# Two conditioned attention layers on one core: the opening of batch 0 rearranged

## What was changed

Newton for batch 0 runs on VectorE; x tiles 2 and 3 are normalised there, 0 and 1 on ScalarE. ScalarE permutes weights and biases. TensorE computes the q and k bias columns directly, in place of a row that is then turned. Group 0's constant k rows are set by VectorE ahead of the statistics. The mask row is made by GpSimd in all batches. Group 0's k copies and its c rows are issued by ScalarE. Of the 24 maxima ahead of step 0, 20 remain, with c turned behind the 17th; the other four are spread over steps 0 to 3. V's bias and weight split and the columns of step 0 move from ahead of the maxima into step 0; the condition's products into steps 2 and 3. Filler matmuls (`keep_busy`) go to TensorE.

```diff
+        START_MAXIMA = HG * TT + 4
+        def maxima_at(b, k, place):
+            left = max(0, TT * LEAD - START_MAXIMA - k) if b == 0 else 0
+            more = 1 if left > 0 and place == TT - 1 else 0
+            n = M_COUNT * b + TT * (LEAD + k) + place - left
+            return [(i // M_COUNT, i % M_COUNT // TT, i % TT) for i in range(n, n + 1 + more) if i < B * M_COUNT]
 # sync: fill_group
-                    sp.wait_ge(stack_set, 3 * g + 3)
+                    if g == 0:
+                        sp.wait_ge(k_rows_set, 2)
+                        sp.wait_ge(q_rows_set, 1)
+                    else:
+                        sp.wait_ge(stack_set, 3 * g)
                     sp.wait_ge(S["mrow_lo"], 1)
...
+                    if at_start and g == 0 and i == 1:
+                        continue
...
-            shift_rows(0, 0)
 # gpsimd (mask_row(b + 1) too, after step 5 of each batch but the last)
+            pool.wait_ge(zero_set, 3)
+            stack_rows(0)
-            piece("ls_next", 0, 0)
             pool.wait_ge(S["newton_next"], NEWTON)
-            stack_rows(0)
+            pool.wait_ge(z_dve, 2)
+            mask_row(0)
 # scalar
+            act.wait_ge(ones_set, 1)
+            act.activation(warm[:, :], three_halves[:, :], ACT.Copy)
...
             for w in (Q0, K0):
                 weight_hi(w)
             piece("z_next", 0, 0)
-            piece("z_next", 1, 0)
...
+            piece("qk", 1, 0)
+            for r, src in ((0, qk_hi), (2, qk_hi), (1, qk_lo), (3, qk_lo)):
+                act.wait_ge(S["qk_hi" if src is qk_hi else "qk_lo"], 2)
+                act.dma_start(ks[0][DH * r:DH * r + DH, :, :].bitcast(F32), src[0:64, 1, 0, :].bitcast(F32))\
+                   .then_inc(fill[0], 16)
+            piece("qk", 2, 0)
...
+            for r, (src, ready) in enumerate(((crow_hi, "c_hi"), (crow_lo, "c_lo"))):
+                act.wait_ge(S[ready], 1)
+                dst = qs[0][ROW_MAX + r:ROW_MAX + r + 1, :, :]
+                act.dma_start(dst.bitcast(F32).rearrange("a h (t p) -> a (h t) p", p=P), src[:, :].bitcast(F32))\
+                   .then_inc(c_in[0], 16)
 # vector
+            dve.memset(ks[0][ROW_MASK:ROW_MAX, :, :].bitcast(F32), 0.0).then_inc(k_rows_set, 1)
+            dve.memset(ks[0][ROW_MAX:ROWS_SHIFTED, :, :].bitcast(F32), 1.0).then_inc(k_rows_set, 1)
...
+            newton_fused(dve, "next", "newton_next", 0)
+            dve.wait_ge(S["newton_next"], NEWTON)
+            for i in (2, 3):
+                dve.tensor_scalar(x_in[:, i, :], x_in[:, i, :], ln["next"]["y"][:, i:i + 1],
+                                  ln["next"]["shift"][:, i:i + 1], ALU.mult, ALU.add).then_inc(z_dve, 1)
...
+            def first_values(place):        # called in step 0, after the maximum of each place
+                if place == 0:
+                    split_bias(slice(0, D), brow[:, 2, :], y_ps[0][0:1, D:2 * D], 2)
+                elif place == 1:
+                    weight_lo(V0)
+                elif place == 2:
...
-            for h in range(LEAD):
-                for t in range(TT):
-                    maximum(0, h, t)
-                if h == HG:
+            for i in range(START_MAXIMA):
+                maximum(0, i // TT, i % TT)
+                if i == HG * TT:
                     piece("c", 0, 0)
 # tensor
+            def keep_busy(bank, count):
+                for _ in range(count):
+                    pe.matmul(bank[:, :], ones_two[:, :], ones_two[:, :].unsqueeze(1).broadcast_to([P, TT, P]),
+                              start=True, stop=True)
-                    for i in range(W_BANKS):
-                        free[i] = (S["m_red"], at("m_red", b, TT * LEAD + 1))
...
+            pe.wait_ge(ones_set, 3)
+            keep_busy(s_ps[0], 8)
             pe.wait_ge(ident_set, 2)
...
+            keep_busy(s_ps[0], 4)
             piece("zt", 0, 0)
             piece("zt", 1, 0)
...
+            keep_busy(s_ps[0], 6)
             pe.wait_ge(w_lo_set, 4)
...
+            for i in range(START_MAXIMA):
+                maxima_scores(0, i // TT, i % TT)
+                keep_busy(s_ps[0], 1)
+                if i == HG * TT:
                     piece("c", 0, 0)
```

More of the change, by code:

```diff
@@ L27 @@
 ROWS_SHIFTED = 98
+MASK_STEP = 5
+CONDITION_STEP = 2
 PLACES = {
@@ L145, in film_seq_kernel @@
         three_halves = sb("three_halves", [P, TT])
+        warm = sb("warm", [P, TT])
         ln = {n: dict(stats=sb(f"stats_{n}", [P, TT, 6]), sum=sb(f"sum_{n}", [P, TT, 2]),
@@ L176, in film_seq_kernel @@
         hid_rows, perm_set, bias_mm, bias_set = sem("hid_rows"), sem("perm_set"), sem("bias_mm"), sem("bias_set")
+        k_rows_set, q_rows_set, z_dve = sem("k_rows_set"), sem("q_rows_set"), sem("z_dve")
         cond_set, film_mm, film_set = sem("cond_set"), sem("film_mm"), sem("film_set")
@@ L371, in fill_group @@
                                         (ks[g], 1, (qk_hi, qk_lo, qk_hi, qk_lo))):
-                    if at_start:
+                    if at_start and g == 0 and i == 1:
+                        continue
+                    if at_start and g > 0:
                         sp.wait_ge(S["qk_lo"], 2 * mc + i + 1)
                     for r, src in enumerate(order):
+                        if at_start and g == 0:
+                            sp.wait_ge(S["qk_hi" if src is qk_hi else "qk_lo"], 1)
                         sp.dma_start(words(stack[DH * r:DH * r + DH, :, :]), words(src[part, i, mc, :]))\
@@ L420, in step @@
                     if first and k == 0:
-                        sp.wait_ge(stack_set, 12)
+                        sp.wait_ge(stack_set, 9)
                     fill_group(*{0: (b, 3), 8: (b + 1, 1), 12: (b + 1, 2)}[k])
@@ L429, in step @@
                     sp.wait_ge(S["m_red"], at("m_red", b, TT * (k + LEAD) + 1))
+                    sp.wait_ge(S["mrow_lo"], at("mrow_lo", b + 1, 1))
                     fill_group(b + 1, 0)
@@ L532, in piece, with mask_row @@
                                        ALU.subtract).then_inc(S[f + "_lo"], 1)
+            def mask_row(b):
+                pool.wait_ge(S["mrow_in"], at("mrow_in", b, 16))
+                pool.tensor_scalar(mrow[:, :], mrow[:, :], -1.0, MASK_PENALTY, ALU.add, ALU.mult)\
+                   .then_inc(S["mrow_shift"], 1)
+                pool.wait_ge(S["mrow_shift"], at("mrow_shift", b, 1))
+                pool.tensor_copy(mrow_hi[:, :], mrow[:, :]).then_inc(S["mrow_hi"], 1)
+                pool.wait_ge(S["mrow_hi"], at("mrow_hi", b, 1))
+                pool.tensor_tensor(mrow_lo[:, :], mrow[:, :], mrow_hi[:, :].bitcast(F32), ALU.subtract)\
+                   .then_inc(S["mrow_lo"], 1)
             def step(b, k, first, last):
@@ L537, in step @@
                         piece(name, n, bb)
+                if k == MASK_STEP and not last:
+                    mask_row(b + 1)
             def tail(b):
@@ L547, in stack_rows @@
                                                    (ks[g][ROW_MAX:ROWS_SHIFTED, :, :], 1.0))):
-                    pool.memset(rows.bitcast(F32), value).then_inc(stack_set, 1)
-                    pool.wait_ge(stack_set, 3 * g + i + 1)
+                    if g > 0:
+                        pool.memset(rows.bitcast(F32), value).then_inc(stack_set, 1)
+                        pool.wait_ge(stack_set, 3 * (g - 1) + i + 1)
+                    elif i == 0:
+                        pool.memset(rows.bitcast(F32), value).then_inc(q_rows_set, 1)
+                        pool.wait_ge(q_rows_set, 1)
             pool.wait_ge(ones_set, 3)
-            piece("ls_next", 0, 0)
+            pool.wait_ge(zero_set, 3)
+            stack_rows(0)
             pool.wait_ge(S["newton_next"], NEWTON)
-            stack_rows(0)
+            pool.wait_ge(z_dve, 2)
+            mask_row(0)
             pool.memset(v_aug[:, :, :], 1.0).then_inc(const_set, 1)
@@ L569, in _ @@
             pool.wait_ge(const_set, 4)
+            stack_rows(2)
             pool.wait_ge(w_lo_set, 6)
@@ L573, in _ @@
             pool.wait_ge(cols_set, 3)
-            stack_rows(2)
             stack_rows(3)
@@ L687, in exponentials, with condition @@
                 act.activation(probs[:, k % 2, j, :], s_ps[j % 2][:, :], ACT.Exp).then_inc(S["exp"], 1)
+            def condition():
+                act.wait_ge(cols_set, 2)
+                act.activation(cond_t[:, :], cols[:, CD:CD + B * EC], ACT.Tanh, scale=0.5).then_inc(cond_set, 1)
+                act.activation(cond_h[:, :], cols[:, CD:CD + B * EC], ACT.Copy, scale=0.5).then_inc(cond_set, 1)
             def step(b, k, first, last):
@@ L693, in step @@
                         piece(name, n, bb)
+                if first and k == CONDITION_STEP:
+                    condition()
             def tail(b):
@@ L697, in tail @@
                     piece(name, n, b, True)
+            act.wait_ge(ones_set, 1)
+            act.activation(warm[:, :], three_halves[:, :], ACT.Copy)
+            act.wait_ge(bias_in, 16 * 3)
+            for i in range(2):
```

(90 more changed lines are left out.)

## The computation

```python
xn  = layer_norm(x, norm_w, norm_b)
q   = (xn @ q_w + q_b).reshape(B, T, H, 16)
k   = (xn @ k_w + k_b).reshape(B, T, H, 16)
att = einsum('bnhl,bmhl->bnmh', q, k) + (1 - mask_row) * -1e6
att = softmax(att, axis=2)                       # over the key tokens m
v   = ((xn @ v_w + v_b) * mask_col).reshape(B, T, H, 16)
y   = einsum('bnmh,bmhl->bnhl', att, v).reshape(B, T, D)
# scale, shift = split(silu(emb) @ emb_w + emb_b)
x   = x + silu(layer_norm(y, ...) * (1 + scale) + shift) @ out_w + out_b
# the second layer: softmax of q over the 16 features, softmax of k over the tokens,
# attn = k^T v per head, y = q attn, and the same output block again
```

## The kernel as it stood

| what | value |
|---|---|
| time, median of 3 | 517.64 us (515.44 to 519.7) |
| the profiled execution: time, span | 517.3 us, 515.6 us |
| mean granted clock of TensorE | 0.883 |
| TensorE busy | 423.2 us (82%) |
| VectorE busy | 336.1 us (65%) |
| ScalarE busy | 273.9 us (53%) |
| GpSimd busy | 97.4 us (19%) |
| chain that ended last | PE 51%, DVE 23%, ACT 10%, issue 6%, POOL 6%, DMA 2% |

### One profiled run, no edit

The page is one execution under the profiler, slowest core; times in us unless marked ns, Lnnn a source line. Parts: engine busy times, 40 slices in busy tenths (PEclk is TensorE's granted clock), DMA queues, the critical chain, the costliest instruction groups (busy, mean ns, idle before and its releaser), DMA issues.

```text
span 515.6 us, 6379 instructions
## 1 busy us (share of the span) xinstructions
PE 423.2 (82%) x2033; PEld 250.6 (49%) x2033; DVE 336.1 (65%) x776; ACT 273.9 (53%) x510; POOL 97.4 (19%) x220
## 2 busy tenths in 40 slices
PE   3848979998998999979999999799889969236843
PEld 0613735333354666635556666365446634135633
DVE  5478668667677887757788787566767532553543
ACT  3300556544558647565577475646655856222522
POOL 6971020000025200020343000303130011101000
PEclk9765789999899999979989999699989988665876
DMA  7697600574280047052800571327000000200001
GB/s 226 206 125 83 125 3 1 84 85 71 56 145 1 1 66 103 22 64 89 140 1 2 81 87 33 54 70 117 1 1 1 4 0 34 69 0 1 0 1 41
DMA packets 22330, 29.56 MB, mean 57 GB/s; under 512 B 3405, under 2 KB 12437, under 8 KB 22297
## 3 DMA queue, kind: packets, MB, share of 16 engines
q1 hardware_dynamic: 21030, 28.11, 31.6%
q10 hardware_dynamic: 1074, 1.05, 0.6%
q0 software_dynamic: 192, 0.01, 0.0%
HBM read 9.75 MB, written 2.10 MB: 23 GB/s over the span
## 4 chain that ended last, share of the span: by engine, by line
PE 51%; DVE 23%; ACT 10%; issue 6%; POOL 6%; DMA 2%; SPq 1%; DVEq 0%; ACTq 0%; POOLq 0%
PE w_ps L1069 12%; PE m_ps L1242 10%; PE y_ps L1270 9%; DVE negmax L994 7%; PE s_ps L1254 7%; PE w_ps L1092 4%; DVE stats_last L747 3%; ACT zn L659 2%; ACT probs L687 1%; PE w_ps L1210 1%; DMA k_stack<-qk_lo 1%; PE m_ps L1069 1%; POOL newton_last L466 1%; ACT x_in L659 1%; POOL newton_last L465 1%
## 5 line engine op out<-in xcount | busy, mean ns | idle before, releaser
L994 DVE TENSOR_REDUCE negmax<-m_ps 128x1 f32<-128x512 f32 x256 | 170.6, 683 | 89.4 <-PE m_ps L1242 88.5
L687 ACT ACTIVATE probs<-s_ps 128x512 f32<-128x512 f32 x256 | 148.0, 597 | 117.9 <-PE s_ps L1254 116.3
L1242 PE MATMUL m_ps<-k_stack,q_stack 96*128 96x512 f32 x256 | 125.7, 500 | 16.8 <-DVE negmax L994 9.9
L1254 PE MATMUL s_ps<-q_stack,k_stack 98*128 98x512 f32 x256 | 107.2, 423 | 4.4 <-ACT probs L687 4.1
L1242 PEld LDWEIGHTS m_ps<-k_stack,q_stack 96*128 96x128 f32 x256 | 52.9, 207 | 91.0 <-DVE negmax L994 68.1
L1270 PE MATMUL y_ps<-probs,v_aug 128*32 128x512 f32 x512 | 75.0, 655 | 0.0
L1254 PEld LDWEIGHTS s_ps<-q_stack,k_stack 98*128 98x128 f32 x256 | 50.6, 199 | 19.2 <-ACT probs L687 11.7
L464 POOL TENSOR_TENSOR newton_last<-rstd_last 128x4 f32<-128x4 f32 x27 | 5.3, 198 | 256.7 <-DVE rstd_last L763 255.3
L1092 PE MATMUL w_ps<-ident,zn 128*128 128x128 f32 x88 | 22.7, 359 | 26.5 <-ACT zn L659 25.9
L1069 PE MATMUL w_ps<-w_hi,at_hi 128*128 128x256 f32 (+1 forms) x78 | 26.6, 341 | 7.7 <-DVE at_lo L875 4.2
L1092 PEld LDWEIGHTS w_ps<-ident,zn 128*128 128x128 f32 x88 | 13.5, 170 | 36.0 <-issue 27.6
(11 more groups left out here) (249 smaller groups left out, 684.7 us busy)
## 6 DMA issues: line engine op xcount, KB each, us to landing
q_stack<-qk_hi SPq DMA_DIRECT2D x32, 128.0 KB
q_stack<-qk_lo SPq DMA_DIRECT2D x32, 128.0 KB
k_stack<-qk_hi SPq DMA_DIRECT2D x32, 128.0 KB
k_stack<-qk_lo SPq DMA_DIRECT2D x32, 128.0 KB
x_res<-in_x SPq DMA_DIRECT2D x4, 512.0 KB, 7.9
out<-x_res SPq DMA_DIRECT2D x4, 512.0 KB, 3.0
x_in<-in_x SPq DMA_DIRECT2D x3, 512.0 KB, 4.1
embw<-in_L_cond_emb_w SPq DMA_DIRECT2D x1, 1024.0 KB, 7.7
```

Of the source, the lines that this page charges most:

```text
L687: act.activation(probs[:, k % 2, j, :], s_ps[j % 2][:, :], ACT.Exp).then_inc(S["exp"], 1)
L994: dve.tensor_reduce(negmax[:, g % 2, TT * j + t:TT * j + t + 1], m_ps[M_BANK[TT * h + t]][:, :], AX.X, ALU.max, negate=True).then_inc(S["m ...
L1242: pe.matmul(m_ps[M_BANK[TT * h + t]][:, :], qs[g][0:ROWS_SCORE, j, P * t:P * t + P], ks[g][0:ROWS_SCORE, j, :], start=True, stop=True).the ...
L1254: pe.matmul(s_ps[j % 2][:, :], ks[g][0:ROWS_SHIFTED, j, P * c:P * c + P], qs[g][0:ROWS_SHIFTED, j, :], start=True, stop=True).then_inc(S[" ...
```

## Forecast, written ahead of the run

TensorE sets the steady state, but the change acts on batch 0's opening, where the limit changes several times. Gains of 4.5 + 3.5 + 1.5 - 2 + 0.5 = 8 us gave 509.5 us, range 505 to 514.5.

## Timing with the edit

Change in run time: +0.95%.

| what | before | after |
|---|---|---|
| time, median | 517.2 us (6 runs, 515.44 to 519.7) | 522.48 us (6 runs, 520.34 to 523.28) |
| the profiled execution: time, span | 517.3 us, 515.6 us | 522.97 us, 521.2 us |
| mean granted clock | 0.883 | 0.894 |
| TensorE, VectorE, ScalarE, GpSimd busy | 423.2, 336.1, 273.9, 97.4 us | 432.8, 334.7, 276.7, 99.8 us |

The ratio is 1.0095 (95% interval 1.0064 to 1.0125): slower by about 1%. Nearly all of it is lost before 74 us. GpSimd ended `shift_next` (the last of the numbers with which x is normalised) for batch 1 at 68.60 us before and at 73.51 after, 4.9 of the 5.6 us by which the two profiled spans differ; from there to the end of the span it was 447.0 us, and is now 447.7.

The account below looks back on a forecast made before the run.

Parts of the forecast that it names:

- The first q/k product some 3 us earlier: Batch 0's opening: Newton and two of four tiles on VectorE bring the first q/k product some 3 us earlier than 16.56.
- The product at full clock if fillers hold it: First q/k product in batch 0's opening: full clock if fillers hold it, so q rows ready about 5 us earlier.
- Group 0's stack copies as the next limit: Before the first maximum: 1.05 MB, 8.9 us of full DMA engines; first maximum at about 28 instead of 32.3, 4.5 us gained.
- ScalarE's queue: Opening of batch 0, at the stack copies: ScalarE's queue spares some issue time, no size given.
- From the first maximum to the first score 16.5 us against 20: Batch 0's opening, 17 maxima and then the return of c: 16.5 us against 20, another 3.5 us gained.
- The 13 us for 17 maxima: Maxima before the turning of c: filler raises the clock, VectorE's 0.70 us then limits; 17 x 0.75 = 13 us.
- The 3.5 us until c is back: Between the 17 maxima and the first score: 3.5 us until c is back.
- The first steps return 1.5 us by full clock and cost 2 us by the work moved into them: First steps: full clock returns 1 to 2 us; four maxima, v bias and v's weight split moved in cost some 2.
- The mask row off VectorE in every batch: Every batch: the mask row leaves VectorE, for at most 1 us in all, entered as 0.5 us in the sum.
- The way to be slower that the prediction named: Opening: half clock, maxima 1.2 us or more, group 1's copies competing; 4 us later, near 522; slower by over 1%: 0.04.

## Afterwards

### Why the prediction was wrong

The prediction was 509.5 us, 8 us faster; measured were 522.48 against 517.2, 5.3 us slower. Cause of the slowdown: the change made TensorE's in-order queue, which had been waiting in the opening, the thing waited for, and it let TensorE run dry at the door of step 0 (the first step in which scores are made). Undoing the first (bias by a row, no ten fillers around the turning of x) gave 517.4 us, covering the second (24 maxima ahead instead of 20) gave 517.2, both together 514.8, below the kernel before (ratio 0.996).

1. The first q/k product some 3 us earlier, since Newton moves to VectorE. This step failed, and it is the largest term: the product came 5.2 us later (21.76 against 16.56). The normalisation did end sooner, but by 0.8 us (`shift_next` at 10.84 instead of 11.60; all four x tiles ready at 12.77 instead of 13.70), as VectorE first had to set the k rows, and TensorE could not take the tiles. ScalarE began to permute only when the v bias had landed, at 6.93, and needed 1.16 us for the biases and 1.91 for the two weights, so TensorE's bias work began at 10.13 instead of 8.19. The bias columns then took 5.86 us (24 records) against 3.57 for the old row (4 records), and the ten fillers 1.9 and 2.3 us. The prediction priced none of the three; it treated work on an idle engine as free. The bias by a row alone brought the product to 18.09 and the kernel to 519.6 us; leaving out the ten fillers alone, to 19.04 and 520.0 us (some 2.4 us less each, hardly clear of noise; both together 4.0 ± 1.8). Nor was the wait read rightly: before the change, the last things in front of the first product were VectorE's `w_lo` (9.84, 1.70 us), mask row (3.0 us) and bias, not Newton. With bias by a row and no ten fillers the product still came at 16.84: the mask row was gone from VectorE, but `w_lo` started 1.8 us later and took 3.30 us. So the 3 us were not there even without TensorE's queue.
2. The product at full clock if fillers hold it. It did run so: six matmuls took 1.40 us against 2.91. It did not pay: without the ten fillers the first six took 2.90, and the kernel was no slower (520.0 us). Nor is it shown that the ten brought the clock up: it rose at about 22 us without them and at 20 to 22 us with them (three traces); with the bias by a row it was up at about 15 us, and without the ten the six took 1.64.
3. Group 0's stack copies as the next limit, 8.9 us of full engines, the first maximum at 28 instead of 32.3. The mechanism held, the size was short: from the first q copy's issue to the last landing it took 11.3 us after and 11.1 before. As the copies started at 24.13 instead of 21.05, the first maximum came at 35.47. ScalarE's queue gave nothing. The Trainium skill, Trainium Kernel Development and Optimization, Key Constraints, states that copies from all queues run on the same 16 engines and that a second queue saves only issue time; by 11.3 against 11.1 us this trace agrees.
4. From the first maximum to the first score 16.5 us against 20. The direction held, the size did not: 18.7 us after. The 13 us for 17 maxima were right (35.47 to 48.69, 13.2 us): the filler raised the clock after about 6 us at half, with 0.86 us for a maximum and its filler against 0.79 before, and then VectorE set the pace. The other term failed: the c rows took 4.6 us to land against 1.9, since they now met full DMA engines. Before, they were issued at 49.2, when those engines were idle, and ahead of batch 1's x. The 3.5 us until c is back were really 5.4 (48.7 to 54.1).
5. The first steps return 1.5 us by full clock and cost 2 us by the work moved into them, 0.5 us in all. This step failed too: first score to `shift_next` of batch 1 took 19.4 us against 16.4. Only three maxima stood behind the turning of c, TensorE ran dry for 3.2 us, and the clock fell to half until about 62 us. With 24 maxima ahead, the v bias and v's weight split still in step 0, and the clock at 1.00, that stretch took 15.4 us (53.54 to 68.91).
6. The mask row off VectorE in every batch, 0.5 us gained: from `shift_next` of batch 1 to the end it was 447.0 us before and is 447.7; no gain shows.
7. The way to be slower that the prediction named, the clock at half through all maxima and group 1's copies in the way of group 0's, had nearly the right time (522 us) by luck: the clock did rise during the maxima, and group 0's copies were hardly held up (11.3 against 11.1 us).

What lies behind the slow landing of the c rows is shown only in part. Holding batch 1's x back until the rows were in shortened it from 4.6 to 3.7 us. In the kernel after, with x held back, with bias by a row and no ten fillers, and with 24 maxima on top of these, read in stretches of 1 us, the rows landed some 1.5 to 2.2 us after the DMA engines had fallen idle; with idle engines, before the change, they took 1.9 us. The Trainium skill, DMA: Bandwidth & Descriptors, Queues, rings and completion order, states that a copy's semaphore increment lands only after every earlier write of that DMA engine, across its queues. The landings agree with that; no run isolates it.

### What to carry to other kernels

Count work put on an idle engine as queue time ahead of whatever that engine must do next: list, in its program order, what stands between now and the first instruction that others wait for. Filler matmuls belong where the operand that follows is still on its way for longer than they last; ahead of work that is ready they stand in its way. Before moving work off an engine to bring a product forward, read from the chain which wait ends last there. A small transfer that gates a stage is to be covered by enough work (here seven maxima instead of three), or issued before the bulk, whichever queue it goes through.

### What the runs showed that was not expected

- A product with one output column is no cheap product. The groups of instructions of the kernel after in 10 to 16 us (busy us, mean ns, then the idle time before):

```profile
L1376 PE MATMUL m_ps<-cols,wperm 128*128 128x1 f32 x16 | 4.1, 358 | 0.0
L1374 PE MATMUL m_ps<-ident,bperm 1*128 1x1 f32 x8 | 2.3, 353 | 4.5 <-ACT wperm L755 4.5
```

  Each of the 12 matmuls in the source is two records, some 0.24 us each (5.86 us over 24), though it moves one column. That is their price at half clock: with batch 1's x held back the recorded clock was 0.50 in 12 to 16 us and the 24 took the same 5.86 us (10.22 to 16.08). What they take at full clock no run shows. Nor was the clock soon up behind them: TensorE was busy for 4.00 of 4 us in 12 to 16 in that run, but the granted clock rose only at about 22 us, and so it did without the ten fillers. With the bias by a row it rose at about 15 us, with the ten fillers and without them.
- VectorE slowed down while GpSimd made the mask row. `w_lo`, four operations of 128x256, took 1.70 us before and 3.39 after, the longest of them 1483 ns against 512; GpSimd's three operations on the mask row ran from 11.88 to 14.63, beside them. The Trainium skill, SBUF — State Buffer, "SBUF: two separate sides", describes one port pair that VectorE operations with two SBUF inputs and GpSimd's take in turn, locked for a whole instruction; the 1483 ns beside GpSimd's 1.32 us subtraction agree with it. In the changed kernel this is hidden behind TensorE's queue; with the bias by a row and no ten fillers the 3.30 us of `w_lo` lie on the chain. That GpSimd's work is the cause was not tested by a run: the mask row later, or back on VectorE, was not tried.
- VectorE took 1.76 us for each memset of 2048 f32 elements per partition, whether over 32 partitions or 2, and the two put off the statistics from 4.38 to 6.17 us.
